# Squares of the FFN in another buffer, copies of turned probabilities on two engines in the last batch, and new step orders

### Which function is being tuned?

```python
x = x + mixer(layernorm(x))
x = x + causal_attention(layernorm(x), ctx, ctx)          # softmax(q k^T) v, 16 heads
x = x + ffn(layernorm(x))

def activation_quant(x):
    scale = 127.0 / clip(max(abs(x), -1), 1e-5)
    return clip(round(x * scale), -128, 127) / scale

def bit_linear(x, w, b, dim):
    x_norm = x / sqrt(mean(x * x, -1) + 1e-6) * dim ** -0.5
    return activation_quant(x_norm) @ (sign(w) * mean(abs(w))).T + b

h = gelu(bit_linear(x, w1, b1, 512))                      # 512 -> 2048
y = bit_linear(h, w2, b2, 2048)                           # 2048 -> 512
```

### What does the change do?

Three things change. The squares of the FFN (only their row sums are used) are written to the bytes of q2, in two alternating halves, and no longer to xc; the waits follow. In the last batch VectorE copies the turned probabilities of the odd heads from PSUM, ScalarE those of the even ones. The order lists of all five engines and the FILL table are replaced; `evac_p` steps stand in VectorE's lists (in batches before the last they do nothing there).

```diff
+        squares = q2[:, :].bitcast(F32)
...
@@ VectorE
+                if step == "evac_p" and b == B - 1:
+                    evac_probT(b, 2 * n + 1)
...
                 if step == "quant_b":
                     if t:
-                        wait(dve, g_sq, b, 4 * t)
+                        wait(dve, qb_ready, b, t)
                     else:
-                        wait(dve, g_sq, b - 1)
+                        wait(dve, qb_ready, b - 1)
...
+            def evac_probT(b, h):
+                ps = R.wait_filled(dve, b, ("PT", h))
+                if h >= 4:
+                    O.wait_filled(dve, b, ("OT", h // 4 - 1))
+                R.drain(v.tensor_copy(probT[h % 4], ps[:, 0:3 * P]), b, ("PT", h))
...
@@ ScalarE
                 if step == "evac_p":
                     for h in (2 * n, 2 * n + 1):
-                        evac_probT(b, h)
+                        if b < B - 1 or h % 2 == 0:
+                            evac_probT(b, h)
...
                 if step == "gelu_sq":
-                    wait(act, qb_ready, b, t + 1)
+                    R.wait_filled(act, b if t else b - 1, ("q2", t - 1 if t else NT - 1, 1))
                     for n in range(4):
                         c = slice(512 * n, 512 * n + 512)
                         wait(act, gelu_ready, b, 4 * t + n + 1)
-                        if n:
-                            wait(act, g_sq, b, 4 * t + n)
-                        a_.activation(xc[:, :], hb[:, c], ACT.Square, accum_out=parts[:, t, 0, n:n + 1]
+                        if n >= 2:
+                            wait(act, g_sq, b, 4 * t + n - 1)
+                        a_.activation(squares[:, 512 * (n % 2):512 * (n % 2) + 512], hb[:, c], ACT.Square, accum_out=parts[:, t, 0, n:n + 1]
                                       ).then_inc(g_sq.sem, 1)
```

VectorE's list for the last batch, the FFN part, before and after (other steps between them left out):

```diff
-DVE_TAIL: quant_a 0, quant_b 0, quant_c 0, ffn_in 0, quant_a 1, requant_a 0, quant_b 1, quant_c 1, requant_b 0, requant_c 0, ffn_in 1
+DVE_TAIL: quant_a 0, quant_b 0, quant_a 1, quant_c 0, quant_b 1, ffn_in 0, quant_c 1, requant_a 0, requant_b 0, requant_c 0, ffn_in 1
```

FILL, the largest entries (batch 0, batches 1 to 6, batch 7), `...` for the rest; the psM and psR entries sum to 285+70, 64+39 and 65+158 before and to 350+58, 38+77 and 37+183 after:

```diff
-    ('F', 1): (3, 21, 5),
+    ('F', 1): (17, 6, 7),
-    ('h1', 1, 0): (0, 0, 6),
+    ('h1', 0, 0): (3, 17, 12),
+    ('h1', 1, 0): (0, 0, 25),
+    ('h1', 1, 2): (0, 0, 15),
-    ('o', 0): (4, 9, 13),
+    ('o', 0): (1, 1, 22),
-    ('q2', 0, 0): (9, 16, 28),
+    ('q2', 0, 0): (27, 29, 4),
-    ('qb', 0): (8, 2, 30),
+    ('qb', 0): (0, 14, 30),
-    ('yT', 1): (12, 30, 3),
+    ('yT', 1): (5, 3, 5),
...
```

More of the change, by code:

```diff
@@ L53 @@
-    ('PT', 14): (0, 0, 4),
-    ('PT', 15): (0, 0, 2),
-    ('PT', 2): (0, 0, 5),
[L56 to L76, removed]
-    ('gate', 3): (3, 0, 0),
-    ('h1', 0, 1): (5, 0, 0),
-    ('h1', 0, 2): (4, 0, 0),
-    ('h1', 0, 3): (5, 0, 0),
-    ('h1', 1, 0): (0, 0, 6),
-    ('h1', 1, 2): (1, 0, 0),
-    ('h1', 1, 3): (1, 0, 0),
-    ('o', 0): (4, 9, 13),
-    ('o', 1): (2, 4, 0),
-    ('q2', 0, 0): (9, 16, 28),
-    ('q2', 0, 1): (10, 5, 0),
-    ('q2', 1, 0): (0, 0, 1),
-    ('q2', 1, 1): (4, 1, 0),
@@ L90 @@
-    ('qT', 0): (0, 0, 3),
-    ('qT', 1): (4, 0, 3),
-    ('qb', 0): (8, 2, 30),
-    ('qb', 1): (0, 0, 5),
[L94 to L99, removed]
-    ('yT', 1): (12, 30, 3),
-    ('yT', 2): (14, 0, 2),
-    ('yT', 3): (22, 6, 8),
+    'SS': (1, 0, 0),
+    'bcdt': (2, 0, 6),
+    'tokc': (30, 0, 0),
+    'toke': (4, 0, 0),
+    ('D', 0): (22, 0, 0),
+    ('D', 2): (21, 7, 3),
@@ new lines @@
+    ('D', 3): (25, 0, 0),
+    ('F', 0): (16, 0, 0),
+    ('F', 1): (17, 6, 7),
+    ('F', 2): (26, 7, 2),
+    ('F', 3): (7, 3, 0),
+    ('OT', 3): (0, 1, 5),
+    ('PT', 0): (0, 0, 1),
+    ('PT', 10): (0, 0, 4),
+    ('PT', 12): (2, 0, 2),
+    ('PT', 14): (0, 0, 3),
+    ('PT', 2): (0, 0, 5),
+    ('PT', 3): (1, 0, 0),
+    ('PT', 4): (0, 0, 1),
+    ('PT', 6): (0, 0, 2),
+    ('PT', 8): (0, 0, 3),
+    ('S', 0): (2, 0, 0),
+    ('S', 10): (0, 0, 2),
+    ('S', 13): (0, 0, 2),
+    ('S', 14): (0, 2, 0),
@@ new lines @@
+    ('S', 2): (0, 0, 3),
+    ('S', 3): (1, 0, 18),
+    ('S', 6): (0, 0, 3),
+    ('S', 8): (1, 0, 0),
+    ('T', 0): (1, 0, 2),
+    ('T', 1): (2, 0, 0),
+    ('XT', 0): (6, 0, 0),
+    ('XT', 1): (20, 0, 0),
+    ('XT', 2): (22, 0, 0),
+    ('XT', 3): (12, 0, 5),
+    ('gate', 0): (5, 0, 0),
+    ('gate', 2): (5, 0, 0),
+    ('gate', 3): (3, 0, 0),
+    ('h1', 0, 0): (3, 17, 12),
+    ('h1', 0, 2): (7, 2, 0),
+    ('h1', 0, 3): (2, 3, 0),
+    ('h1', 1, 0): (0, 0, 25),
+    ('h1', 1, 2): (0, 0, 15),
@@ new lines @@
+    ('h1', 1, 3): (0, 0, 9),
+    ('o', 0): (1, 1, 22),
+    ('o', 1): (1, 5, 4),
+    ('out', 0): (3, 0, 0),
+    ('q2', 0, 0): (27, 29, 4),
+    ('q2', 0, 1): (5, 4, 0),
+    ('q2', 1, 1): (5, 0, 3),
+    ('qT', 0): (0, 0, 5),
+    ('qb', 0): (0, 14, 30),
+    ('qb', 1): (0, 0, 5),
+    ('xT', 0): (24, 0, 0),
+    ('xT', 1): (2, 0, 0),
+    ('xs', 0): (2, 0, 0),
+    ('xs', 1): (13, 0, 0),
+    ('xs', 2): (6, 0, 0),
+    ('xs', 3): (3, 0, 0),
+    ('yT', 0): (23, 1, 0),
+    ('yT', 1): (5, 3, 5),
@@ L103 @@
+    ('yT', 2): (0, 5, 7),
+    ('yT', 3): (25, 6, 2),
 }
 PE_HEAD = (
[11 rows of a table removed]
-PE_BODY = (
[11 rows of a table removed]
-PE_TAIL = (
[11 rows of a table removed]
[11 rows of a table added]
+PE_BODY = (
[11 rows of a table added]
+PE_TAIL = (
[11 rows of a table added]
 PE_ORDER = (PE_HEAD, PE_BODY, PE_TAIL)
 DVE_HEAD = (
[14 rows of a table removed]
-DVE_BODY = (
[14 rows of a table removed]
-DVE_TAIL = (
[14 rows of a table removed]
[15 rows of a table added]
+DVE_BODY = (
[15 rows of a table added]
+DVE_TAIL = (
[16 rows of a table added]
 DVE_ORDER = (DVE_HEAD, DVE_BODY, DVE_TAIL)
 ACT_HEAD = (
[15 rows of a table removed]
-ACT_BODY = (
[15 rows of a table removed]
-ACT_TAIL = (
[14 rows of a table removed]
[15 rows of a table added]
+ACT_BODY = (
[14 rows of a table added]
+ACT_TAIL = (
[15 rows of a table added]
 ACT_ORDER = (ACT_HEAD, ACT_BODY, ACT_TAIL)
 POOL_HEAD = (
[7 rows of a table removed]
-POOL_BODY = (
[7 rows of a table removed]
-POOL_TAIL = (
[7 rows of a table removed]
[7 rows of a table added]
+POOL_BODY = (
[7 rows of a table added]
+POOL_TAIL = (
[7 rows of a table added]
 POOL_ORDER = (POOL_HEAD, POOL_BODY, POOL_TAIL)
```

### What does the profiler show before the change?

One profiled execution on the slowest core, in us unless ns is written; L12 is line 12 of the kernel. 1 busy time (PEld: TensorE's weight loads), 2 busy tenths in 40 slices (PEclk: granted clock), 3 DMA queues, 4 the chain that ended last, 5 costly groups with the idle time before them and its releaser, 6 DMA issues. The chain is left out here.

```text
span 1056.7 us, 20997 instructions
## 1 busy us (share of the span) xinstructions
PE 981.4 (93%) x7967; PEld 705.6 (67%) x7997; DVE 736.8 (70%) x1539; ACT 718.7 (68%) x1505; POOL 377.7 (36%) x306
## 2 busy tenths in 40 slices
PE   6997899999998999999998999999998999899857
PEld 4876487756775577666875577665876577675534
DVE  6777386876778676885868677785878666784354
ACT  2575287865888478873888468874878558874645
POOL 9265203740336303650237203660136303561010
PEclk9999999999999999999999999999999999999988
DMA  9447131120321022220313103320313002311000
GB/s 295 141 142 250 40 83 41 41 71 1 92 69 53 31 53 57 65 71 1 93 42 81 31 21 74 81 71 1 93 41 78 34 3 71 81 46 34 2 1 21
DMA packets 30820, 68.62 MB, mean 65 GB/s; under 512 B 5888, under 2 KB 10496, under 8 KB 30592
## 3 DMA queue, kind: packets, MB, share of 16 engines
q1 hardware_dynamic: 30720, 67.29, 22.8%
HBM read 62.56 MB, written 4.72 MB: 64 GB/s over the span
## 5 line engine op out<-in xcount | busy, mean ns | idle before, releaser
L769 PE MATMUL psM<-xT,winT 128*128 128x256 f32 (+1 forms) x1152 | 262.1, 381 | 4.4 <-ACT xT L1320 4.4
L1519 POOL TENSOR_TENSOR lring<-lring,tokc 128x1024 f32<-128x1024 f32 x64 | 126.5, 1976 | 371.7 <-ACT tokc L1367 231.4
L769 PEld LDWEIGHTS psM<-xT,winT 128*128 128x128 f32 (+1 forms) x1152 | 210.3, 187 | 43.6 <-issue 8.7
L1417 ACT ACTIVATE prob<-psR,nb 128x128 f32<-128x128 f32 (+1 forms) x256 | 104.3, 425 | 24.4 <-DVE nb L1278 18.3
L884 PE MATMUL psM<-woutT,gs 128*128 128x512 f32 x256 | 114.9, 602 | 1.0 <-POOL gs L1545 1.0
L421 PE MATMUL psM<-zero 128*128 128x256 bf16 x734 | 95.3, 279 | 9.8 <-POOL minus_half L1500 6.9
L1034 DVE TENSOR_TENSOR lring<-lring,gramd 128x1024 f32<-128x1024 f32 x64 | 83.7, 1320 | 14.4 <-ACT lring L1401 14.1
L421 PEld LDWEIGHTS psM<-zero 128*128 128x128 bf16 x734 | 70.5, 100 | 25.6 <-POOL minus_half L1500 6.8
L1023 DVE SCALAR_TENSOR_TENSOR xs<-psM,vec,xs 128x255 f32<-128x255 f32 (+2 forms) x192 | 82.2, 475 | 6.9 <-ACT xs L1337 4.4
L884 PEld LDWEIGHTS psM<-woutT,gs 128*128 128x128 f32 x256 | 48.5, 192 | 56.7 <-issue 54.7
L1508 POOL TENSOR_TENSOR pt<-pt,minus_half 128x1 f32<-128x1 f32 (+1 forms) x40 | 24.3, 609 | 169.6 <-DVE pt L1193 72.7
(11 more groups left out here) (185 smaller groups left out, 1980.5 us busy)
## 6 DMA issues: line engine op xcount, KB each, us to landing
lring<-cum_rows SPq DMA_DIRECT2D x128, 256.0 KB, 4.7
x_in<-in_x_dram SPq DMA_DIRECT2D x8, 512.0 KB, 7.3
winT<-in_winT_dram SPq DMA_DIRECT2D x8, 512.0 KB, 8.4
kq<-in_ctxT_dram SPq DMA_DIRECT2D x8, 512.0 KB, 4.8
cx<-in_ctx_dram SPq DMA_DIRECT2D x8, 512.0 KB, 3.9
out_dram<-ot SPq DMA_DIRECT2D x16, 256.0 KB, 2.3
hb<-in_w1T_dram SPq DMA_DIRECT2D x8, 256.0 KB, 6.8
att<-in_w1T_dram SPq DMA_DIRECT2D x8, 256.0 KB, 5.8
```

The lines of the kernel that those rows point to most:

```text
L769: ins = pe.matmul(ps[0:n, T * j:T * j + T], winT[:, k, c0:c0 + n], xT[:, k, :], start=(k == 0), stop=(k == KH - 1))
L1417: i = a_.activation(prob[:, h % 2, P * t:P * t + P * (t + 1)], ps[:, P * t:P * t + P * (t + 1)], ACT.Exp, bias=nb[:, h, t:t + 1], scale=1. ...
L1519: g_.tensor_tensor(t, t, tokc[:, a, HG * g:HG * g + HG].unsqueeze(2).to_broadcast([P, HG, CH]), ALU.subtract).then_inc(diff_ready.sem, 1)
```

### What were the times without the change?

| | before |
|---|---|
| median of 3 runs | 1054.63 us (1053.6 to 1056.89) |
| the profiled execution | 1058.66 us |
| its span in the profile | 1056.7 us, 20,997 instructions |
| PE (TensorE) busy | 981.4 us, 93% |
| DVE (VectorE) busy | 736.8 us, 70% |
| ACT (ScalarE) busy | 718.7 us, 68% |
| POOL (GpSimd) busy | 377.7 us, 36% |
| psM / psR matmuls of L421 (the fillers) | 734, 95.3 us / 462, 65.2 us |

### What happened to the run time?

About level: a run takes 0.31% less time than it did.

The changed kernel takes 1052.19 us (median of 8 runs, 1049.79 to 1054.58), the kernel before in the same session 1055.41 us (8 runs, 1052.94 to 1057.6). The ratio is 0.9969, interval 0.9957 to 0.998: 3.3 us faster, where 6.6 us were forecast. The profiled execution took 1051.05 us with a span of 1049.3 us.

A forecast was written before the change was run, and what follows sets the result against it. The prediction took TensorE to bound the middle batches and a serial chain the part behind the last mixer. It summed 1054.6 + 1 - 3 - 3 - 1.5 = 1048 us, range 1038 to 1058.

The forecast's parts named there:

- Head and body, counted together as +1 us: Head and middle batches: TensorE is the limit, its work stays, added fillers cost little; +1 us, uncertain by some 6 us.
- The FFN of the last batch, -3 us by the squares' new room: Last batch's FFN: tile 1 is quantised while TensorE works on tile 0, so tile 1's bias step ends earlier; -3 us.
- The attention, -3 us by copies on VectorE: Last batch's attention: eight of ScalarE's 16 copies of turned heads, 4.1 us, go to VectorE; counted -3 us.
- The clock, -1.5 us: End of the kernel, granted clock 0.87: more filler around the FFN may give back 1 to 2 us; counted -1.5.
- The way to the other side: Middle batches: added fillers and new waits cost 2 us in each of six, 12 us, ending at 1059; slower 0.15.

### Why was the prediction right in its direction and wrong in its size?

The forecast was 1048 us: 1054.6, +1 for body and head, -3 for the FFN of the last batch, -3 for its attention, -1.5 for the clock. Measured were 1052.19 us, a ratio of 0.9969. The main cause of the missing 3 to 4 us is the new head: with the five head lists and batch 0's mixer fillers of before, and all else as changed, the kernel took 1046.19 us, a ratio of 0.9893. The change pays 8.0 us (0.76%, give or take 2 us) for its head; the head ran from 0 to 134.1 us in the changed kernel's trace and to 124.7 us with the old lists.

**Head and body, counted together as +1 us.** This step failed. The argument was made from the middle batches, where TensorE is busy 111 to 114 of 117 us, and carried over to the head, which it does not describe: the head is a first pass with weights still loading, where every engine waits for another. By the ratios the head is +8.0 us; body and tail together are -11.3 us (1 - 0.9893). With the order lists, filler counts and copies of the tail alone set back, the time rose by 8.6 us. That leaves about -2.7 us for the body, with about 3 us of uncertainty, so by this sum it may be nothing; in the traces it is -4.1 us. That the added fillers of the middle batches cost little fits the traces: TensorE's busy time in the body rose by 7.1 us and its idle time fell by 11.2 us. No run set them back by themselves.

**The FFN of the last batch, -3 us by the squares' new room.** The mechanism was right and was found in the chain. From tile 0's subtraction into xc to the end of tile 1's bias step it took 26.7 us before (1013.11 to 1039.82) and 20.4 us after (1012.50 to 1032.92), 6.3 us less. Tile 0's requantisation followed its last square by 4.9 us before and by 2.0 us after, since tile 1's quantisation no longer stands between: 2.9 us, the forecast's term. The squares themselves followed the last bias step's end in 4.0 us and now in 3.1 us, because two buffers spare each its wait for the one ahead: 0.9 us. Together that is 3.8 us for the forecast's 3. The rest is the clock: tile 0's matmuls took 5.85 us at the lowered clock and now 3.47 us, 2.4 us less. The room alone does not do it: with the old tail lists and filler counts and the squares in q2's bytes the tail was 88.5 us, as before. There the room brought a wait of its own of 2.5 us, which the forecast did not count: tile 1's squares wait until TensorE has turned tile 0's q2, and 28 fillers stood ahead of that. In the changed kernel this turning ends at about 1033.1 us, and tile 1's squares start at 1033.48, 0.6 us behind the last bias step, as before.

**The attention, -3 us by copies on VectorE.** The forecast had ScalarE's exponentials as links of the chain, with the copies between them in ScalarE's list. Taking the copies back to ScalarE cost 2.7 us of time by the ratios, which allow 0.5 to 5 us, so the term fits. Against the kernel before, the stretch up to the last value matmul fell by only 2.1 us (41.1 to 39.0). With the copies taken back it was 43.1 us, but in that trace the clock fell to 0.64 for 9 us of it, so what the copies gain and what the new order around them costs can't be told apart.

**The clock, -1.5 us.** The tail's granted clock rose from 0.92 to 1.00 in the traces, above all in tile 0's matmuls (2.4 us). Those 2.4 us can't be credited to the change. Ahead of these matmuls TensorE waits 2.6 us for tile 0's qb with the old tail lists and 2.9 us with the new ones; with the old lists put back the matmuls ran at full clock, and with the new lists but all copies on ScalarE they did not (15 in 4.5 us). What the new order does remove is the fall at tile 1. Where tile 1's quantisation came late, TensorE waited 8.0 us for it (before), 7.3 us (old tail lists) and 7.7 us (squares in xc), and the clock behind that was 0.50, 0.50 and 0.54; in the changed kernel the wait is 0.6 us and the clock stays at 1.00. Together the tail brought 8.6 us by the ratios with and without the old tail lists (1.0051 against 0.9969), where 7.5 us were forecast. But the kernel with the old lists has the new wait of 2.5 us in it, so against the kernel before the gain may be smaller; the traces give 8.9 us, with the clock of single executions in it.

**The way to the other side** that the forecast named, new waits and fillers in the middle batches for 12 us, did not happen. The cost sat where the forecast had not looked.

What in the new head costs the 8 us stays open. Its first visible lateness is early: the fourth projection waits until 34.2 us for a PSUM bank that VectorE drains, and the decays' second part starts on VectorE at 44.8 us, where it started at 34.4 us in the old order; the first diagonal block then starts at 69.0 us and not 63.2. But moving that part to 34.4 us (ratio 0.9975), setting batch 0's 65 added fillers back (0.9993), TensorE's and ScalarE's old order up to the turning of the decays together with the old fillers (0.9989), GpSimd's and SyncE's old lists (0.9961), and the latter with ScalarE's signs of the late weights earlier (0.9979) all left the ratio within the changed kernel's interval (0.9957 to 0.998) or above it. The late weights' preparation and the chain of diagonal blocks end within a few microseconds of each other in each of these kernels, and both pass through VectorE's list; VectorE's head list and the rear of TensorE's were never set back by themselves.

### What carries over to other kernels?

Cut a trace at the same event in every batch and forecast head, body and tail each from its own rows; a list of steps replaced everywhere is three changes. When a wait is lifted, the fillers and the order around it are tuned to its absence: undoing one of them alone measures the mismatch as well (11.3 us here, where the wait itself was 2.9 us; and a new wait of 2.5 us where the old filler counts met the new room). And in a stretch where all engines wait for each other, one step moved on one engine moves the wait and not the end.

### What did the runs show of the hardware?

- Small operations of VectorE in the head stretch when GpSimd works. The same subtraction of two 64x256 tensors took 0.36 us with the old head and 1.65 us in the changed kernel, and another, two operations later, 0.42 and 2.00 us; in the changed kernel GpSimd scales weights until 31.1 us, with the old head until 27.8. The start times, as each trace has them:

```profile
L1102 DVE SCALAR_TENSOR_TENSOR small_dts<-small_dts x1: 1649/1649/1649, 25.7 to 25.7; 64x256 f32<-64x256 f32 x1
...
L1105 DVE TENSOR_TENSOR small_dts<-small_dts x1: 2002/2002/2002, 29.4 to 29.4; 64x256 f32<-64x256 f32 x1
```

```profile
L1103 DVE SCALAR_TENSOR_TENSOR small_dts<-small_dts x1: 359/359/359, 25.7 to 25.7; 64x256 f32<-64x256 f32 x1
L1105 DVE TENSOR_TENSOR small_dts<-small_dts x1: 1996/1996/1996, 26.1 to 26.1; 64x256 f32<-64x256 f32 x1
L1106 DVE TENSOR_TENSOR small_dts<-small_dts x1: 422/422/422, 28.1 to 28.1; 64x256 f32<-64x256 f32 x1
```

  And GpSimd's operations at that time in the changed kernel (start us, us, what):

```profile
25.15 1.89 POOL L1589 TENSOR_TENSOR woutT<-woutT,vec 128x1024 f32<-128x1024 f32 x1 [3.39 <-DMA woutT<-in_woutT_dram]
27.00 4.11 POOL L1585 TENSOR_TENSOR winT<-winT,vec 128x1024 f32<-128x1024 f32 x2
```

  The Trainium skill, page "SBUF — State Buffer", section "SBUF: two separate sides", says that a VectorE operation with two SBUF inputs and a GpSimd operation that reads SBUF exclude each other from a shared pair of ports, and that whichever starts first holds it for its whole instruction. The trace agrees: both stretched operations read two SBUF inputs, and each ends 0.3 us, nearly its own short length, behind the end of a GpSimd operation (27.34 behind 27.04, 31.41 behind 31.11). The product between the two subtractions took 2.0 us with either head; with the old one it ended at 28.1 us, 0.3 us behind GpSimd's scaling of woutT. That scaling took 2.19 us there and 1.89 us in the changed kernel, so beside the subtraction that took 0.36 us it was GpSimd that lost 0.3 us. The two start within 0.1 us of each other, and the trace does not settle which came first.

- Filler matmuls on zeros take 0.11 us at the full clock of 2.4 GHz and about 0.2 us where it is granted at 1.2 GHz: 9 took 0.98 us and 25 took 5.14 us in the kernel with the squares in xc. Where they stand on the chain they cost about twice as much when the clock is low. In the tail the clock was 0.50 to 0.54 behind each of the three recorded waits of 7.3 to 8.0 us ahead of tile 1's matmuls, and 1.00 in the changed kernel, where that wait is 0.6 us. In the same kernels and the one with all copies on ScalarE, TensorE waits 2.6 to 2.9 us ahead of tile 0's matmuls, and these ran at full clock in three and under a lowered one in two (0.58 and 0.66), so a wait of that length alone does not settle it.
